# Pairs of bins innermost in the one-hots of layer 0, and edge sums over both column halves

## What was changed

The block one-hots are written for two bins at once, 392 columns by 2 with the pair innermost, from a table in which every number stands twice; the ring holds three pairs in place of six single bins, and TensorE reads every second element. The bin's block number is kept in fp16. In layer 0 the eight edge matmuls of a unit write alternately to rows 0 to 63 and 64 to 127 of the bank, and VectorE adds the two halves one after the other.

```diff
-    RING = 6
+    RING = 3
-    ADDS_AFTER = list(itertools.accumulate(1 if i is None else 3 for _, _, i in UNITS))
+    ADDS_AFTER = list(itertools.accumulate(2 if i is None else 4 for _, _, i in UNITS))
...
-        iota_x = sb("iota_x", [P, COLUMNS], FP16)
+        iota_two = sb("iota_two", [P, COLUMNS, 2], FP16)
...
-        count_16 = iota_x[:, 0:WINDOW]
+        count_16 = iota_two[:, 0:WINDOW, 0]
...
+        x_h = [build[:, at + n * BINS // 2:at + (n + 1) * BINS // 2].bitcast(FP16) for n in range(2)]
...
-            def add_edges(bank, at, done, column=0):
+            def add_edges(bank, at, done, column=0, half=0):
                 to = edge_resid[0:WIDE, bass.ds(at, WINDOW)]
-                dve.tensor_tensor(to, bank[0:WIDE, column:column + WINDOW], to, ALU.add).then_inc(done, 1)
+                of = bank[half * D:half * D + WIDE, column:column + WINDOW]
+                dve.tensor_tensor(to, of, to, ALU.add).then_inc(done, 1)
...
-                if UNITS[u][2] is None:
-                    add_edges(window[0], at, S["added"], 2 * WINDOW)
-                else:
-                    add_edges(window[0], at, S["added"], WINDOW)
+                column = (2 if UNITS[u][2] is None else 1) * WINDOW
+                add_edges(window[0], at, S["added"], column)
+                if UNITS[u][2] is not None:
                     add_rows(window[0], at, S["added"], held + 1)
+                reach(dve, S["added"], ADDS_AFTER[u] - 1)
+                add_edges(window[0], at, S["added"], column, 1)
...
-                    next_step(dve.tensor_copy(x_f[d % 2], x_i))
+                    next_step(dve.tensor_copy(x_h[d % 2], x_i))
...
-                def hot_bin(t, i):
+                def hot_pair(t, i):
...
-                    slot = number % RING
-                    reach(dve, S["bin_done"], number - RING + 1)
-                    dve.tensor_scalar(ring[:, slot, :], iota_x[:, :], x_f[d % 2][:, b:b + 1], None,
+                    reach(dve, S["bin_done"], (number - RING + 1) * 2)
+                    dve.tensor_tensor(ring[:, number % RING, :, :], iota_two[:, :, :],
+                                      x_h[d % 2][:, b:b + 2].unsqueeze(1).to_broadcast((P, COLUMNS, 2)),
                                       ALU.is_equal).then_inc(S["bin_hot"], 1)
...
+            def edge_sums_halves(bank, k, hot, column):
+                for j in range(TILES):
+                    half = slice((j % 2) * D, (j % 2 + 1) * D)
+                    ins = pe.matmul(bank[half, column:column + WINDOW], edge_bits[:, k, j * WIDE:j * WIDE + D],
+                                    tile_of(hot, j), start=j < 2, stop=j >= TILES - 2)
+                return ins
...
-                    pe.wait_ge(S["bin_hot"], number + 1)
+                    pe.wait_ge(S["bin_hot"], pair + 1)
...
-                              ring[:, slot, :], start=True, stop=True).then_inc(S["bin_done"], 1)
+                              ring[:, pair % RING, :, number % 2], start=True, stop=True).then_inc(S["bin_done"], 1)
...
-                        edge_sums(window[0], u % 2, onehot_of(u % 2), 2 * WINDOW).then_inc(S["summed"], 1)
+                        edge_sums_halves(window[0], u % 2, onehot_of(u % 2), 2 * WINDOW).then_inc(S["summed"], 1)
...
-                        edge_sums(window[0], k, onehot_of(k), WINDOW).then_inc(S["summed"], 1)
+                        edge_sums_halves(window[0], k, onehot_of(k), WINDOW).then_inc(S["summed"], 1)
```

More of the change, by code:

```diff
@@ L232, in bass_gnn_resnorm @@
         lane_words = LANE_RING * LANE_BINS * P // 2
-        ring_words = RING * COLUMNS // 2
+        ring_words = RING * COLUMNS
         lane_ring = build[:, 0:lane_words].bitcast(BF16).rearrange(
             "p (r h w j) -> p r h w j", r=LANE_RING, h=LANE_BINS // 2, j=2)
-        ring = build[:, lane_words:lane_words + ring_words].bitcast(BF16).rearrange("p (r c) -> p r c", r=RING)
+        ring = build[:, lane_words:lane_words + ring_words].bitcast(BF16).rearrange(
+            "p (r c j) -> p r c j", r=RING, j=2)
         at = lane_words + ring_words
-        outside, lane_and_x, x_f0, x_f1 = (build[:, at + n * BINS:at + (n + 1) * BINS] for n in range(4))
+        outside, lane_and_x = (build[:, at + n * BINS:at + (n + 1) * BINS] for n in range(2))
         key_i = bin_i = outside.bitcast(I32)
         x_i = lane_i = lane_and_x.bitcast(I32)
-        x_f = (x_f0, x_f1)
-        at += 4 * BINS
+        at += 2 * BINS
         lane_h = [build[:, at + n * BINS // 2:at + (n + 1) * BINS // 2].bitcast(BF16) for n in range(2)]
+        at += BINS
+        x_h = [build[:, at + n * BINS // 2:at + (n + 1) * BINS // 2].bitcast(FP16) for n in range(2)]
         at += BINS
@@ L1003, in _ @@
             dve.wait_ge(S["const_i"], 1)
-            dve.tensor_copy(iota_x[:, :], count_i[:, 0:COLUMNS]).then_inc(S["const"], 1)
+            dve.tensor_copy(iota_two[:, :, :], count_i[:, 0:COLUMNS].unsqueeze(2).to_broadcast((P, COLUMNS, 2))
+                            ).then_inc(S["const"], 1)
             dve.wait_ge(S["const_i"], 2)
@@ L1469, in hot_lanes @@
                                       lanes.to_broadcast((P, LANE_BINS // 2, P, 2)), ALU.is_equal).then_inc(S["lane_hot"], 1)
-                def hot_bin(t, i):
+                def hot_pair(t, i):
                     d, v = divmod(t, CHUNKS)
-                    b = v * PER_WINDOW + i
-                    number = t * PER_WINDOW + i
-                    slot = number % RING
-                    reach(dve, S["bin_done"], number - RING + 1)
-                    dve.tensor_scalar(ring[:, slot, :], iota_x[:, :], x_f[d % 2][:, b:b + 1], None,
+                    b = v * PER_WINDOW + 2 * i
+                    number = t * PER_WINDOW // 2 + i
+                    reach(dve, S["bin_done"], (number - RING + 1) * 2)
+                    dve.tensor_tensor(ring[:, number % RING, :, :], iota_two[:, :, :],
+                                      x_h[d % 2][:, b:b + 2].unsqueeze(1).to_broadcast((P, COLUMNS, 2)),
                                       ALU.is_equal).then_inc(S["bin_hot"], 1)
@@ L1483, in four_bins @@
                         hot_lanes(t, i)
-                        for j in range(LANE_BINS):
-                            hot_bin(t, LANE_BINS * i + j)
+                        for j in range(LANE_BINS // 2):
+                            hot_pair(t, LANE_BINS // 2 * i + j)
                 def unit(u):
```

## The program it belongs to

```python
def conv(h, W, b):                       # first network, three times, relu between
    m = jnp.concatenate([h[dst], h[src], edge_attr], axis=1) @ W + b
    return jax.ops.segment_sum(m, dst, num_segments=n_nodes)

def _gcn_conv(x, W, b, src, dst, norm, n_nodes):      # second network, twice
    h = x @ W
    msgs = h[src] * norm[:, None]
    return jax.ops.segment_sum(msgs, dst, num_segments=n_nodes) + b

x = _layernorm(x + L0_gnn(x, edge_attr, edge_index, ...))
x = _layernorm(x + L1_gnn(x, edge_index, ...))
```

## The kernel as it stood

| | |
|---|---|
| device time, median of 3 | 4308.05 us (4303.13 to 4312.77) |
| span of the profiled execution | 4299.9 us |
| PE busy, whole span | 4051.5 us (94%) |
| DVE busy, whole span | 2109.7 us (49%) |
| ACT busy, whole span | 1216.1 us (28%) |
| POOL busy, whole span | 2758.5 us (64%) |
| from 300 to 600 us: PE, DVE, ACT busy | 293.6, 256.8, 223.3 us, granted clock 1.00 |

### Profiler output for the unedited kernel

The page is one execution under the profiler, slowest core; times in us unless marked ns, Lnnn a source line. Parts: engine busy times, 40 slices in busy tenths (PEclk is TensorE's granted clock), DMA queues, the critical chain, the costliest instruction groups (busy, mean ns, idle before and its releaser), DMA issues.

```text
span 4299.9 us, 78064 instructions
## 1 busy us (share of the span) xinstructions
PE 4051.5 (94%) x29419; PEld 2055.6 (48%) x29420; DVE 2109.7 (49%) x5385; ACT 1216.1 (28%) x1924; POOL 2758.5 (64%) x2739
## 2 busy tenths in 40 slices
PE   1499999999999999999999999999999999999999
PEld 0244444444444445555555555554555545545554
DVE  5588888888888412222214544543223322333333
ACT  1677777777777400000001111100000000000000
POOL 0376666666665147777737777763777774777775
PEclk7799999999999999999999999999999999999999
DMA  4466666666666787777797777778777779777775
GB/s 59 116 202 215 203 218 205 206 214 204 215 209 208 211 239 214 217 214 213 213 254 216 217 214 218 218 229 241 209 219 214 222 210 260 217 204 223 214 215 172
DMA packets 1001715, 901.04 MB, mean 210 GB/s; under 512 B 271634, under 2 KB 945498, under 8 KB 1001243
## 3 DMA queue, kind: packets, MB, share of 16 engines
q1 hardware_dynamic: 870586, 741.41, 57.2%
q0 software_dynamic: 74880, 115.33, 10.4%
q10 hardware_dynamic: 55874, 39.22, 3.2%
HBM read 742.60 MB, written 153.10 MB: 208 GB/s over the span
## 4 chain that ended last, share of the span: by engine, by line
PE 69%; POOL 12%; issue 6%; DVE 5%; DMA 4%; ACT 1%; SPq 1%; ACTq 0%; DVEq 0%; POOLq 0%
PE dense_sum L1789 18%; PE pair L1789 13%; POOL row_parts L695 11%; PE dense_sum L1820 11%; PE pair L1780 8%; PE pair L1820 7%; PE window L1598 2%; PE window L1604 2%; PE conv L1695 1%; DVE work L1478 1%; PE conv L1698 1%; DMA index_held<-in_src_dram 1%; DMA row_parts<-table_b,index_held 1%; PE pair L1604 1%; PE window L1609 1%
## 5 line engine op out<-in xcount | busy, mean ns | idle before, releaser
L1789 PE MATMUL dense_sum<-counts,parts 128*128 128x448 fp8e4 x5880 | 1378.5, 354 | 8.5 <-DMA counts<-matrix 6.0
L695 POOL DMA_INDIRECT row_parts<-table_a,index_held x928 | 966.2, 1041 | 487.5 <-issue 342.6
L695 POOL DMA_INDIRECT row_parts<-table_b,index_held x928 | 957.2, 1031 | 433.8 <-issue 380.3
L954 ACT CAST counts<-pair 128x784 fp8e4<-128x784 f32 x1120 | 883.6, 814 | 267.5 <-PE pair L1780 241.3
L1789 PEld LDWEIGHTS dense_sum<-counts,parts 128*128 128x128 bf16 x5880 | 555.5, 98 | 525.7 <-issue 78.8
L1789 PE MATMUL pair<-counts,parts 128*128 128x448 fp8e4 x3920 | 790.1, 353 | 0.0
L1478 DVE TENSOR_SCALAR work<-iota_x,work 128x392 bf16<-128x392 f16 x2240 | 644.0, 340 | 149.8 <-PE pair L1780 147.1
L1780 PE MATMUL pair<-work 128*128 128x392 bf16 x2240 | 655.0, 335 | 29.8 <-ACT counts L954 16.2
L1820 PE MATMUL dense_sum<-counts,parts 128*64 128x448 fp8e4 x5880 | 665.5, 359 | 0.0
L744 POOL DMA_INDIRECT row_parts<-table_x,index_held x464 | 531.1, 1145 | 126.8 <-issue 121.0
L1789 PEld LDWEIGHTS pair<-counts,parts 128*128 128x128 bf16 x3920 | 363.9, 98 | 385.2 <-issue 69.3
(11 more groups left out here) (203 smaller groups left out, 2737.4 us busy)
## 6 DMA issues: line engine op xcount, KB each, us to landing
counts<-matrix SPq DMA_DIRECT2D x700, 784.0 KB
matrix<-counts SPq DMA_DIRECT2D x140, 784.0 KB
row_parts<-table_a,index_held POOLq DMA_INDIRECT x928
row_parts<-table_b,index_held POOLq DMA_INDIRECT x928
work<-deg_dram ACTq DMA_DIRECT2D x56, 224.0 KB
work<-dinv_dram ACTq DMA_DIRECT2D x56, 224.0 KB
edge_in<-in_edge_attr_dram SPq DMA_DIRECT2D x195, 64.0 KB
table_a<-turned_parts SPq DMA_DIRECT2D x56, 168.0 KB
```

The source lines that it names most:

```text
L695: pool.indirect_dma_start(out=row_parts[:, k, j, :], out_offset=None, in_=tables[layer], in_offset=bass.IndirectOffsetOnAxis(ap=of_tile(j) ...
L954: act.copy(to[:, :, :, i, :], pair_bank[number % 2][:, :, 0:COLUMNS].rearrange("p i (b c) -> p i b c", c=SPAN), saturate=False).then_inc(S ...
L1789: pe.matmul(dense_of(layer, batch), parts[:, c * CHUNK + i, 0:2 * D], counts_of(slot, i), start=first, stop=False)
```

## Measured

New time over old: 1.053, so slower.

The changed kernel takes 4532.02 us (4529.46 to 4547.26, 3 runs) against 4308.05 us: ratio 1.053, 95% interval 1.0489 to 1.057, or 224 us slower. The profiled execution of it has a span of 4545.4 us. Nearly all of it lies in layer 0: ScalarE's last cast of a pair starts at 1455.7 us before and at 1691.8 us after, 236 us later, and the spans differ by 245.5 us.

The account below looks back on a forecast made before the run. The prediction took TensorE to bound layer 0: 21 us saved on edge sums, up to 5 lost at batch ends and a few to evictions, about 16 us net, giving 4,291 us, range 4,262 to 4,312.

Parts of the forecast that it names:

- TensorE sets the pace in layer 0 and VectorE mostly waits for it: Layer 0's steady stretch: TensorE's matmuls are nearly all of the chain of waits, VectorE's bin one-hots only 3.8%.
- Alternating column halves save about 0.11 us per unit, 21 us in all: Layer 0's edge sums on TensorE: 0.46 us a unit falls to 0.35, over 196 units; by busy time perhaps 41 us.
- the casts: ScalarE's evictions in layer 0: some of the edge-sum saving turns into waiting for them, a few us.
- A pair compare takes 560 ns, 0.48 us of VectorE's time: VectorE's bin one-hots in layer 0: one compare of 784 replaces two of 392, saving 0.1 us a pair.
- Pairs delay the first bin only at batch ends, 5 us: Layer 0's twenty batch ends: first bin about 0.25 us later and an add longer, perhaps 5 us lost.
- The strongest way to the other side, about 4,500 us, was a compare at half speed: VectorE's fp16 pair compare at twice the cost per element, about 0.9 us, makes VectorE the bound; slower overall given 0.13.

## Looking back

### Why the prediction was wrong

The main cause of the 224 us: building two bins' one-hots in one compare turned VectorE's single-input `tensor_scalar` instructions into `tensor_tensor` instructions with two SBUF inputs, and while such instructions follow each other without a gap many of GpSimd's gathers and subtractions are held up for microseconds. From 300 to 1,400 us, 92 of 628 of them lasted over 2 us, against 9 of 738 in the kernel before. Gathered rows then land late, TensorE stops ahead of their sums, and starts again at a lower clock. With the gathers and the edge subtractions taken off GpSimd in layer 0, the changed kernel took 4320.6 us (one run) in place of 4532.0, and the kernel before 4279.0 in place of 4308.1: about 180 of the 224 us came through GpSimd. With the pair compares alone the kernel took 4543.1 us; with the same hand-off by pairs but the old compares it took 4325.8 us. The subtractions and the gathers were relieved together, so their shares weren't told apart. Nor was it told apart whether the compare's second SBUF input matters or that it is one longer instruction in place of two.

- *TensorE sets the pace in layer 0 and VectorE mostly waits for it.* The first half is true of the trace before. The second misreads it: ahead of its bin compares VectorE waited for TensorE 129.5 us of 1,100, and it was busy for 936. The prediction took the little idle time that there was for slack.
- *Alternating column halves save about 0.11 us per unit, 21 us in all.* The saving on TensorE is real: 50 ns of busy time for each edge matmul in place of 78. The net was missed. With the halves alone the kernel took 4321.9 us against 4300.7 us, 21 us slower. The second add lengthened runs of adds that stand between two rounds of compares: in one such run six adds went one after the other, and TensorE got no bin from 809.94 to 813.45 us. Its idle time ahead of the bin products rose from 9.2 to 47.0 us in 1,100, of it 21.9 us for compares and 14.4 us for ScalarE's casts. The prediction had named the casts as a way in which part of the saving could go, and put a few us on it.
- *A pair compare takes 560 ns, 0.48 us of VectorE's time.* It took 570 ns, and 0.54 us of busy time against 0.58 us for two single ones, so the compare itself was sized nearly right. The Trainium skill, "VectorE: DVE Perf Modes", section "The perf-mode tier table (the rule you actually need)", gives `tensor_tensor` 2x as its cap in bf16; the trace agrees with a faster mode: 682 ns for a one-hot of 1,024 elements with the pair innermost, against 1,212 ns for the one of the later layers, whose second operand is constant innermost.
- *Pairs delay the first bin only at batch ends, 5 us.* Mis-sized: handing over by pairs, with nothing else changed, cost 25 us (ratio 1.0056, 1.0038 to 1.0074). Over layer 0 TensorE waited for compares 63 times and 25 us in all, against 25 times and 10 us before, so it was not at batch ends alone. This 25 us and the 21 us of the halves account for about the 42 us that the change costs when GpSimd is out of the way; whether they add up like this was not tried by itself.
- *The strongest way to the other side, about 4,500 us, was a compare at half speed.* The time came near it, by another mechanism: the compare ran at the rate of the other compares.
- *What was left out* is the step that failed: the prediction summed TensorE and VectorE and never asked what else used the time in which VectorE ran single-input compares. It put nothing for GpSimd, and about 180 us came through it. The trace before had the sign of it: GpSimd's subtraction of 128x128 took 394 ns at best, 506 ns in the median and 2,140 ns at worst.

How the hold-up looks: a gather that takes 0.94 us at its quickest took 4.87 us, and ended 0.8 us after the last of VectorE's two-input `tensor_tensor` instructions, which had run from 635.35 to 640.03 us without a gap. VectorE let go only when its rings were full, since TensorE had stopped for want of those very rows. In the kernel before VectorE was just as busy around a gather at 344.09 us, but from 345.14 us on with four single-input compares, and the gather ended at 346.05. The Trainium skill, "SBUF — State Buffer", section "Who interferes with whom", says that a VectorE instruction with two SBUF inputs contends with a GpSimd instruction that reads SBUF, and that one with at most one SBUF input, outside the two-port modes, does not. The traces agree in the mean: the gathers' mean was 1,065 to 1,146 ns in the runs with single-input compares and 1,364 to 1,394 ns in the two with plain pair compares. They don't agree in each case: with the column halves alone and single-input compares, four subtractions were held over 5.7 us, beside 14 of these compares each, and in the changed kernel a gather at 375.07 us took 0.96 us beside two-input instructions. Which mode the single-input compares ran in no run here shows. The same section infers that `tensor_tensor` leaves the writing of DMA descriptors alone; the gathers here were held off nonetheless, 4.87 us. That need not contradict it, for a gather here also reads its indices from SBUF; what part of the gather was held no run shows.

The clock took a share. The granted clock was 1.00 from 300 to 1,200 us before and 0.95 to 0.97 after; after a stop of 4.4 us it was 0.55 for 2.8 us. How the loss divides can be read over layer 0 as a whole, where TensorE has the same matmuls (8,675 from 150 to 1,460 us before, 8,679 from 150 to 1,700 us after). Its idle time rose from 58 to 248 us: ahead of the gathered-row sums from 5 to 126, for GpSimd's subtractions from 2 to 18, for VectorE's compares from 10 to 50. Its busy time rose from 1,252 to 1,302 us, though the edge matmuls became cheaper. So most of what came through GpSimd was plain waiting, some 138 us, and lower clock is the likely rest; no run held the clock apart.

### What to carry to other kernels

Before a VectorE instruction is changed in kind, look at what GpSimd does meanwhile: a `tensor_tensor` that costs VectorE no more than the `tensor_scalar` instructions it replaces can starve gathers that TensorE needs, and the cost shows on a third engine. The sign in a profile is a GpSimd instruction whose longest duration is many times its shortest. And work moved from the bound engine to its feeder, such as a second add, is paid for where it stands in the feeder's order, not in the mean of its idle time.

### What the runs showed of the hardware that was not expected

- GpSimd can be held off not for one instruction of VectorE but across many that follow each other without a gap: 4.87 us for a gather of 0.94 us, and 5.54 us for a subtraction that takes 0.40 us. Of the 44 gathers over 2 us in the changed kernel (300 to 1,400 us), 37 ended 0.82 us after VectorE had fallen idle.
- It is common where these instructions have two SBUF inputs (92 of 628 over 2 us) and rare where most have one (9 of 738), but single-input compares don't rule it out: with the column halves alone, four subtractions lasted over 5.7 us.
- Short memsets (60 ns) between two-input instructions don't always end a hold-up: a gather stayed held for 5.86 us across several. Yet the kernel was 83 us faster with them (4449.3 against 4532.0 us), which isn't explained.
- After 4.4 us without a matmul the granted clock was 0.55 over the next 2.8 us.
- Eight edge matmuls of 64 output columns, alternating between the column halves, used 50 ns of busy time each against 78 ns in one half, with 128 columns streamed in both.
